# Scaling rows by their routing weights on ScalarE, one step later, instead of on GpSimd

**Profile.** How to read it: one execution, slowest core, us unless ns; L and a number is a source line. 1 busy time by engine, 2 the same in 40 slices (tenths; PEclk the granted TensorE clock), 3 DMA queues, 4 the chain that set the end, 5 groups by cost and what they waited for, 6 DMA issues and landing times.

```text
span 712.8 us, 14986 instructions
## 1 busy us (share of the span) xinstructions
PE 620.6 (87%) x4016; PEld 549.6 (77%) x4017; DVE 523.1 (73%) x1186; ACT 285.3 (40%) x570; POOL 258.5 (36%) x355
## 2 busy tenths in 40 slices
PE   4799999697897969698998889898889888999995
PEld 3698888697887869687787777687778777878884
DVE  4976888787778878878468656777778777865665
ACT  3144636254361625436364343343333333422321
POOL 3036324518053451816248501433343333440000
PEclk9999999898898989988999989999999999999999
DMA  7000404114140411327397874322232323317994
GB/s 254 17 30 1 149 1 161 48 59 148 59 146 2 149 58 59 119 60 255 124 367 256 287 252 171 103 85 87 88 104 89 89 89 96 94 63 250 313 316 153
DMA packets 58950, 93.58 MB, mean 131 GB/s; under 512 B 5800, under 2 KB 48168, under 8 KB 56616
## 3 DMA queue, kind: packets, MB, share of 16 engines
q1 hardware_dynamic: 50928, 72.68, 31.3%
q0 software_dynamic: 7184, 20.10, 7.8%
q10 hardware_dynamic: 808, 0.42, 0.2%
HBM read 54.22 MB, written 38.96 MB: 131 GB/s over the span
## 4 chain that ended last, share of the span: by engine, by line
PE 55%; DVE 15%; issue 12%; ACT 7%; DMA 6%; POOL 2%; DVEq 1%; SPq 1%; POOLq 0%; ACTq 0%
PE ps L1351 41%; PE ps L1428 4%; PE ps L1417 3%; PE ps L1344 2%; ACT xn L732 2%; PE ps L1625 2%; PE ps L1648 2%; DVE prob L1000 2%; DMA w_raw<-in_w 2%; ACT probT L725 1%; DVE st L900 1%; ACT we_sb L769 1%; DVE mx L993 1%; DMA ys_scratch<-ye,yidx 1%; DVE gf L1207 1%
## 5 line engine op out<-in xcount | busy, mean ns | idle before, releaser
L698 POOL DMA_INDIRECT ys_scratch<-ye,yidx x72 | 70.6, 981 | 136.4 <-DMA ys_scratch<-ye,yidx 70.3
L1351 PE MATMUL ps<-we_sb,xsT 128*128 x432 | 112.6, 396 | 6.3 <-DVE xsT L1261 6.3
L1351 PE MATMUL ps<-kbd,qT 128*128 (+3 forms) x384 | 75.6, 351 | 26.8 <-DVE qT L1154 25.8
L1351 PE MATMUL ps<-x2t_sb,sw_sb 128*128 (+1 forms) x384 | 96.4, 402 | 0.9 <-DMA x2t_sb<-x2t_scratch 0.9
L1351 PEld LDWEIGHTS ps<-we_sb,xsT 128*128 128x128 f32 x432 | 76.2, 188 | 20.3 <-issue 7.9
L1351 PEld LDWEIGHTS ps<-kbd,qT 128*128 128x128 f32 x384 | 63.7, 213 | 32.5 <-issue 20.9
L1351 PEld LDWEIGHTS ps<-x2t_sb,sw_sb 128*128 128x128 f32 x384 | 72.4, 195 | 15.3 <-issue 1.1
L863 ACT ACTIVATE hT<-ps 128x256 fp32r<-128x256 f32 x72 | 27.7, 385 | 127.5 <-PE ps L1648 127.5
L1428 PE MATMUL ps<-vblk,probT 128*128 (+1 forms) x640 | 78.4, 279 | 0.0
L1428 PEld LDWEIGHTS ps<-vblk,probT 128*128 128x128 f32 x640 | 76.9, 197 | 0.9 <-DVE attn L1021 0.2
L725 ACT ACTIVATE probT<-ps 128x512 f32<-128x512 f32 (+1 forms) x96 | 46.8, 522 | 76.2 <-PE ps L1417 75.9
(11 more groups left out here) (156 smaller groups left out, 1080.0 us busy)
## 6 DMA issues: line engine op xcount, KB each, us to landing
xs<-xs_scratch SPq DMA_DIRECT2D x72, 130.0 KB, 2.1
x2t_scratch<-x2T SPq DMA_DIRECT2D x8, 1024.0 KB, 4.1
x2t_sb<-x2t_scratch SPq DMA_DIRECT2D x8, 1024.0 KB, 7.4
xa<-in_x SPq DMA_DIRECT2D x8, 512.0 KB, 4.6
xr<-in_x SPq DMA_DIRECT2D x8, 512.0 KB, 4.5
x_scratch<-x SPq DMA_DIRECT2D x8, 512.0 KB, 3.2
x_sb<-x_scratch SPq DMA_DIRECT2D x8, 512.0 KB, 6.5
w_raw<-in_w SPq DMA_DIRECT2D x8, 512.0 KB, 5.8
```

The source lines that it names most:

```text
L698: pool.indirect_dma_start(ys_d, bass.IndirectOffsetOnAxis(yidx[:, j:j + 1], 0), ye[:, j, :], None).then_inc(y_out[j].sem, 16)
L1351: ins = nc.tensor.matmul(o, lhsT(a), rhs(b), start=first and n == 0, stop=last and n == len(PASSES) - 1, **kw)
```

**Starting point.**

| what | value |
|---|---|
| time, median of 3 runs | 713.57 us (712.74 to 715.68) |
| span of the profiled execution | 712.8 us |
| TensorE matmul busy | 620.6 us (87%) |
| VectorE busy | 523.1 us (73%) |
| ScalarE busy | 285.3 us (40%) |
| GpSimd busy | 258.5 us (36%) |
| chain that ended last | PE 55%, DVE 15%, issue 12%, ACT 7%, DMA 6%, POOL 2% |

**Task.**

```python
x = x + xattn(layernorm(x), ctx, mask)             # 16 heads, 77 keys
xt = layernorm(x).reshape(-1, 256)
scores = softmax(xt @ gate_w.T)                    # 8 experts
top_vals, idx = top_k(scores, 2)
weights = take_along_axis(scores, idx, axis=1)
xs = xt[:, None, :] * weights[:, :, None]          # the rows, scaled by routing weight
for e in range(8):
    h = silu(xs @ w1[e].T + b1[e])
    y += sum_k((h @ w2[e].T + b2[e]) * (xs @ w3[e].T + b3[e]) * (idx == e))
z = (silu(xt @ sw1.T) * (xt @ sw2.T)) @ sw3.T      # shared expert
out = x + y + z
```

**Modification.** GpSimd's `scale_rows` is gone; the casts of positions and row numbers that it held are in `scatter`. ScalarE does the products as 8 activations of 128x256 per group, with the weight as the per-row scale. In step `s` it scales group `s - 2` in four pairs: one behind each of the first two exps and one behind the first probability eviction of each. The scatter of group `s - 2` stays in step `s`. Groups 6 and 7 are scaled among the shared-expert SiLUs, group 7 after its routing exp. The fifth expert's weight split waits for the last scatter as well.

```diff
-            def scale_rows(g):
-                w_ok.wait(pool, g)
+            def scatter(g):
+                pos_ok.wait(pool, g)
                 scat.wait(pool, g - 1)
                 apart(pool)
+                nc.gpsimd.tensor_copy(posi[:, :], posf[:, :]).then_inc(posi_ok.sem, 1)
                 nc.gpsimd.tensor_copy(scaled[:, :, D:D + 1].bitcast(I32), ids[:, :].unsqueeze(2)).then_inc(ids_ok.sem, 1)
-                for k in range(2):
-                    last = nc.gpsimd.tensor_tensor(scaled[:, k * TT:(k + 1) * TT, 0:D], xn2[:, :, :],
-                                                   wtop[:, :, k:k + 1].broadcast_to([P, TT, D]), ALU.mult)
-                last.then_inc(scaled_ok.sem, 1)
                 ids_ok.wait(pool, g)
                 apart(pool)
                 nc.gpsimd.tensor_scalar(ids[:, :], ids[:, :], float(GT), None, ALU.add).then_inc(idsn_ok.sem, 1)
                 idsn_ok.wait(pool, g)
-            def scatter(g):
-                pos_ok.wait(pool, g)
-                scat.wait(pool, g - 1)
-                apart(pool)
-                nc.gpsimd.tensor_copy(posi[:, :], posf[:, :]).then_inc(posi_ok.sem, 1)
                 scaled_ok.wait(pool, g)
...
-                if ffn:
-                    scale_rows(g)
...
             scatter(NG - 2)
-            scale_rows(NG - 1)
             scatter(NG - 1)
...
+            def scale_rows(g, tiles):
+                if tiles[0] == 0:
+                    w_ok.wait(act, g)
+                    scat.wait(act, g - 1)
+                for t in tiles:
+                    for k in range(2):
+                        last = nc.scalar.activation(scaled[:, k * TT + t, 0:D], xn2[:, t, :], ACT.Copy,
+                                                    scale=wtop[:, t, k:k + 1])
+                if tiles[-1] == TT - 1:
+                    last.then_inc(scaled_ok.sem, 1)
...
                 if k == NW + E // 2:
                     scaled_ok.wait(act, NG - 1)
+                    scat.wait(act, NG - 1)
...
+                behind = ffn and not (isinstance(s, int) and s == 1)
                 if att:
                     exp_tile(s, 0)
-                    probT_tile(s, 0)
+                    if behind:
+                        scale_rows(s - 2, (0,))
+                    probT_tile(s, 0, (0,))
+                    if behind:
+                        scale_rows(s - 2, (1,))
+                    probT_tile(s, 0, (1, 2))
                     exp_tile(s, 1)
-                    probT_tile(s, 1)
+                    if behind:
+                        scale_rows(s - 2, (2,))
+                    probT_tile(s, 1, (0,))
+                    if behind:
+                        scale_rows(s - 2, (3,))
+                    probT_tile(s, 1, (1, 2))
...
             silu(0, 1)
+            scale_rows(NG - 2, (0, 1, 2, 3))
             x2T_done.wait(act, NG - 2)
...
             etop_exp(NG - 1)
+            scale_rows(NG - 1, (0, 1, 2, 3))
```

More of the change, by code:

```diff
@@ L611, in kbd_blocks @@
                 last.then_inc(s_kbd, 1)
-            def scale_rows(g):
-                w_ok.wait(pool, g)
-                scat.wait(pool, g - 1)
-                apart(pool)
-                nc.gpsimd.tensor_copy(scaled[:, :, D:D + 1].bitcast(I32), ids[:, :].unsqueeze(2)).then_inc(ids_ok.sem, 1)
-                for k in range(2):
-                    last = nc.gpsimd.tensor_tensor(scaled[:, k * TT:(k + 1) * TT, 0:D], xn2[:, :, :],
-                                                   wtop[:, :, k:k + 1].broadcast_to([P, TT, D]), ALU.mult)
-                last.then_inc(scaled_ok.sem, 1)
[L624 to L627, removed]
             def scatter(g):
@@ L634, in scatter @@
                 nc.gpsimd.tensor_copy(posi[:, :], posf[:, :]).then_inc(posi_ok.sem, 1)
+                nc.gpsimd.tensor_copy(scaled[:, :, D:D + 1].bitcast(I32), ids[:, :].unsqueeze(2)).then_inc(ids_ok.sem, 1)
+                ids_ok.wait(pool, g)
+                apart(pool)
+                nc.gpsimd.tensor_scalar(ids[:, :], ids[:, :], float(GT), None, ALU.add).then_inc(idsn_ok.sem, 1)
+                idsn_ok.wait(pool, g)
                 scaled_ok.wait(pool, g)
```

**Effect.** Run time went down by 3.3%.

The kernel takes 690.8 us (median, 688.96 to 691.16) where the kernel before, beside it, takes 714.6 us. The ratio is 0.9672 with a 95% interval of 0.964 to 0.9703: 23.8 us faster. The profiled execution has a span of 687.1 us.

What follows compares the result with a forecast made beforehand. The prediction took TensorE's wait for VectorE's posM, held beside GpSimd's products, as the bound in the attention steps. Its terms, 30 - 7 + 7 - 3 - 9 = 18 us gained, gave 695 us, range 684 to 706 us.

Steps and rivals of the forecast that it cites:

- posM's hold as the limit: Attention steps: TensorE waits for VectorE, whose posM takes 6.41 us, as long as two GpSimd tensor products, and ends with them.
- The term of 30 us: Gain claimed from freeing posM in the attention steps: six steps times about 5.0 us of blocking.
- Bias add still catching posM in half of the steps, 7 us: GpSimd's bias add stays and still holds posM 2.4 us in about half of the six steps; 7 us off the gain.
- The matmuls after the wait get faster, 7 us: Scores after qT on TensorE run faster without the wait: 1.6 us in four or five steps, 7 us gained.
- The pairs of row scalings on ScalarE, 3 us: Eight ScalarE activations a step, 590 ns each, mostly in idle time; charged 0.5 us a step, 3 us lost.
- The stall behind the steps, 9 us: Last group's scaling on ScalarE waits for the previous group's scatter, delaying the shared block's SiLU; TensorE idles about 9 us.
- The slower outcome that the prediction named: Bias add holds posM in all steps, pairs sit on the exp chain, tail loses 9 us: 727 us; slower chance 0.04.
- the sum of 18 us: Forecast net gain for the whole kernel: 30 - 7 + 7 - 3 - 9 = 18 us, so 695 us.

**Why the prediction was right in direction and size, and where its terms missed.**

The main cause. VectorE's small product posM, which reads two SBUF tensors, no longer stands still beside GpSimd in the loop, because GpSimd's bias add xr now starts 0.7 to 0.8 us behind it and the row products that followed it are gone from GpSimd. Before, five loop steps held posM for 5.36 to 6.51 us and the step ahead of them for 1.39 us, where it needs 0.22 us: 30 us in all. TensorE waited behind it, and a step lasted 41.0 to 42.2 us; with posM free it lasts 34.4 to 34.6 us. The six steps gave 36.0 us. The last step and the shared-expert stage took 1.8 and 7.6 us back, the start and the experts 0.9 us, and 25.7 us remain between the two profiled spans (23.8 us between the medians).

- **posM's hold as the limit: right.** The prediction read it from posM ending when GpSimd's two products end. The sizes of the hold in all runs bear it out: 0.22 us when posM comes first by 0.7 us or more, 2.25 to 2.71 us with only the bias add on GpSimd, 5.36 to 6.51 us with the bias add and the products. The term of 30 us was right in sum, though not as six equal steps.
- **Bias add still catching posM in half of the steps, 7 us: the step that missed most.** It caught none in the profiled run. The prediction saw that the casts (the cast of the row numbers and the add to them, which the change moves ahead of the scatter) start the bias add about 0.6 us later, but still let it catch posM in half of the steps. In the kernel before, posM's start stood 0.12 to 0.24 us ahead of the bias add's, or about 0.94 us behind it; in the changed kernel's loop steps it is 0.7 to 0.8 us ahead. With the casts alone moved and the products left on GpSimd, the six steps fell from 243.07 to 224.01 us and the kernel took 696.2 us; with the products alone moved they fell to 216.27 us and it took 696.3 us, as it also paid for a wait of ScalarE behind the steps. So the casts, which look like bookkeeping, carry much of the gain. That none was caught is in part luck: with the last group's products put back on GpSimd, which leaves the loop as it is, the bias add caught posM in one of the five loop steps, and that step took 37.18 us.
- **The matmuls after the wait get faster, 7 us: right.** The six steps gave about 6 us more than the 30 us of holding. In the kernel before TensorE idled 4.4 to 5.5 us ahead of the first scores of a step (the products of queries and keys), and these took 3.7 us at a granted clock of 0.50, the lower level; in the changed kernel they follow without a wait and take 2.07 us at 1.00. With the row products alone moved the wait was 1.4 to 1.7 us, and they took 2.07 to 2.10 us in four of five loop steps, 2.73 us in the other.
- **The pairs of row scalings on ScalarE, 3 us: too dear.** They cost nothing that can be seen in the first six steps: a free step lasts 33.7 to 34.5 us without them and 34.4 to 34.6 us with them. One scaling takes 0.50 us, eight in a row 3.30 us, not the 590 ns apiece and 4 us taken from the layer-norm rows.
- **The stall behind the steps, 9 us: right in mechanism and nearly in size.** ScalarE waits 8.28 us for the scatter of the group before, TensorE idles 9.29 us, and the stage is 7.6 us longer. With the last group's products alone back on GpSimd the stage falls by 9.35 us and the kernel takes 678.4 us.
- **The slower outcome that the prediction named did not come:** the bias add did not hold posM in the profiled run, and with steps as long as without them the pairs did not hold up the exps.

The two terms that missed, 7 and 3 us, were both too cautious, so the sum of 18 us fell short of the measured 23.8 us.

The Trainium skill, page "SBUF — State Buffer", section "Who interferes with whom", says that a VectorE instruction with two SBUF inputs contends with a GpSimd instruction that reads SBUF, and that one with at most one SBUF input does not, outside VectorE's two-port modes. The traces agree: posM was held up to 6.51 us, while qT, with one input in PSUM, took 0.75 us beside the bias add. The Trainium skill, same page, section "SBUF: two separate sides", says that of the two the one that starts first gets the shared ports for its whole instruction and the other waits. Here the measurement is stricter, going by recorded starts: posM's was 0.12 us ahead of the bias add's and it was still held for 6.41 us, until the products behind the bias add had ended too. In the last step `onehot`, another small VectorE instruction with two SBUF inputs, started 0.53 us ahead of the bias add and took 2.97 us where it needs 0.22 us. A lead of 0.7 us was enough in every loop step of the changed kernel's profile.

What stays open: part of the last step's 1.8 us. In that step TensorE's layer-norm transposes start 15.73 us after its beginning in the changed kernel, 15.10 us with the casts alone moved and 14.53 us before, so about 0.6 us may have come with the pairs on ScalarE. The hold of `onehot` is 0.4 us longer than the one that the bias add put on `dtop`, another such instruction, in the last step before the change. With the row products alone moved the transposes are as late (15.71 us), but the granted clock stayed at 1.00 where in the changed kernel it was 0.50 for about 6 us, and the step took 36.3 us instead of 38.4 us. Why the clock fell in one and not in the other is not shown. Runs without a profile may differ in how many steps collide; only the profiled ones were seen.

**What to carry to other kernels.**

A tiny VectorE instruction whose duration is twenty times that of its siblings is being held, not working: look for what ends when it ends, and ask which of the two comes first before asking how to make the other shorter. Starting the other one half a microsecond later can be worth nearly as much as taking work away from it (19 us and 27 us in the six steps here), but it is a margin that a dip in TensorE's clock can eat; shortening what it collides with caps the price. When work moves to an engine that others wait for, look at the one place outside the loop where its input arrives late: in-order ScalarE made a wait of 8 us for a DMA, behind which nothing had stood still on GpSimd, into TensorE's idle time.

**What the runs showed of the hardware that was not expected.**

- The hold is not over when the GpSimd instruction that it met ends. It lasted through the bias add and the products together (6.41 us for 2.37 us of bias add and 3.74 us of products with a cast of 0.20 us between), with no pause between them.
- A dip of the clock can bring the collision about. With the casts alone moved and a granted clock of 0.87 between layer norm and posM, posM came 1.02 us later and met the bias add; at 1.00 it stayed ahead. The kernel before shows the same stretch at 13.54 us with a clock of 0.87 and at 12.47 us with 1.00. What brings this dip is not shown: with the casts alone moved the first one came in a step after a free one, so it needs no collision before it.
